# Eight-expert stages by routing: rows sent to bins by GpSimd, 23 pieces of 512 rows by indirect transfer, sums in the following stage

## The chip, the cores and the metric

One core of one Trainium2 chip runs the whole program in one launch. Times are microseconds of device time. The kernel before took 3518.36 us (median of 3 runs, 3517.84 to 3519.85).

## The reference

The input x has 16 x 256 = 4096 rows of 128 floats. Twelve residual stages follow one another, each of the form x = x + c * stage(layernorm(x)). In their order: an eight-expert layer ("ffn0"), softmax attention, "ffn0" again, a sixteen-expert layer with a capacity per expert ("ffn1"), linear attention, "ffn1" again, an eight-expert layer with a shared expert ("ffn2"), an encoder of eight layers ("att2"), "ffn2" again, a six-bit quantised linear layer ("ffn3"), blocked attention, "ffn3" again. The change is about "ffn2", cut here to what matters (c is 0.5):

```python
scores = softmax(xf @ gate_w.T); _, idx = top_k(scores + gate_b, 2)
rw = zeros((T, E)).at[arange(T)[:, None], idx].add(take_along_axis(scores, idx))   # E = 8, T = 4096
h = silu((einsum('td,edh->teh', xf, w1) + b1) * (einsum('td,edh->teh', xf, w3) + b3))  # h: 176 wide
y = einsum('te,ted->td', rw, einsum('teh,ehd->ted', h, w2) + b2)
z = silu((xf @ sw1 + sb1) * (xf @ sw3 + sb3)) @ sw2 + sb2
return y + z
```

Only two of eight experts have a weight other than zero in a row, so the sum over e has two terms.

## The kernel before

x lies in SBUF all the time as 8 chunks of 512 rows (4 tiles of 128 rows). Every stage has one function per engine (in KINDS, line 2827: PE, VectorE, ScalarE, GpSimd, SyncE), and `build` writes the stages one after another into each engine's queue; each queue is worked off in order, and semaphores tie the engines together. `x_done` counts the chunks that a stage has finished.

Layer norms are made per chunk by `ln_stats` on VectorE (lines 125 and 128), `ln_rstd` (137, 139) or `ln_shift` (148 to 154) on GpSimd, `ln_apply` on VectorE (180) or `ln_scale` on ScalarE, `ln_turn` on PE (192) and `ln_copy` on ScalarE (203).

The eight-expert stage ("ffn2") computes all experts on all rows. The nine experts' 1584 hidden columns (eight and the shared one) are cut in 13 groups of 128. For each of 8 x 13 steps PE makes a gate and an up product (lines 2147 and 2148), ScalarE adds a bias (2327), VectorE multiplies (2240), ScalarE takes the silu (2333), VectorE weighs with the routing weights (2249), which PE has spread by a bf16 product (2157), and PE adds four products into the output (2171). `finish` (2253) adds half of that to x.

The sixteen-expert stage ("ffn1") already routes. Its first part runs over the 8 chunks: the shared expert, the router, and on GpSimd eight indirect DMAs a chunk (line 1040) that send each row twice, to the bins in DRAM of its two experts. The second part runs over 16 experts of 640 rows: SyncE loads weights (1194) and rows (1200), PE turns the rows (1071), widens (1081, 1082, 1087) and narrows (1097, 1098), and SyncE stores the results (1215). The stage that follows (linear attention, or "ffn2") fetches each row's two results with eight indirect DMAs a chunk (`fetch_results`, 1236; ring of 2 chunks) and adds them to x by weight on VectorE (`combine_first` 1262, `combine_second` 1272, `combine_x` 1281) ahead of that chunk's statistics.

The quantised stage ("ffn3") scales blocks of 32 on VectorE, rounds them, multiplies them back on ScalarE (line 790, 16 activations a chunk), and turns and multiplies them on PE.

The encoder ("att2") goes through 134 steps g, in each of which every engine works on several of the 128 units (a layer of a batch of 256 rows): for instance VectorE adds a bias (2591), masks the state (2582), and takes two sets of norm statistics per step; GpSimd makes two rstd (2550, 2552).

Of the kernel before, what the change touches and what calls it, by code (L numbers as in the profile page):

```python
# [101 lines left out]
class Stage:  # L102
# [10 lines left out]
def ln_stats(k, s, i, combined=0):  # L113
# [251 lines left out]
def expert_layouts(f, rows):  # L365
    def chunks(gate, up, down, E):

        n = -(-(E + 1) * F // P)
        pad = n * P - (E + 1) * F
        g, u = (np.pad(np.concatenate(list(a), 1), ((0, 0), (0, pad))).reshape(D, n, P) for a in (gate, up))  # L370
        dn = np.pad(np.concatenate(list(down), 0), ((0, pad), (0, 0))).reshape(n, P, D).transpose(1, 0, 2)
        return np.concatenate([np.stack([g, u], 2).reshape(D, -1), dn.reshape(P, -1)], 1)

# [9 lines left out]
    def selectors(E):  # L383
        n = -(-(E + 1) * F // P)
        of = np.arange(n * P) // F
        return all_rows(np.tile(np.arange(E + 1)[:, None] == of[None, :], (3, 1)))

    def biases(a, shared):
        n = -(-(E2 + 1) * F // P)
        v = np.concatenate([a.reshape(-1), shared])  # L390
        return np.pad(v, (0, n * P - v.size)).reshape(n, P).T

    cat = lambda experts, shared: list(experts) + [shared]
    b2 = np.concatenate([f["L2_ffn_b2"], f["L2_ffn_sb2"][None]], 0)
# [8 lines left out]
        "ffn8": chunks(cat(f["L2_ffn_w1"], f["L2_ffn_sw1"]), cat(f["L2_ffn_w3"], f["L2_ffn_sw3"]),  # L403
                       cat(f["L2_ffn_w2"], f["L2_ffn_sw2"]), E2),
# [332 lines left out]
def ffn3_vector(k, s):  # L737
# [20 lines left out]
    for i in range(NC):  # L758
# [8 lines left out]
        if i + 2 < NC:  # L767
            ln_stats(k, s, i + 2)
# [2190 lines left out]
```

## Time and profile before

| | before |
|---|---|
| median of the runs | 3518.36 us |
| profiled execution: time, span | 3509.62 us, 3508.0 us |
| busy: PE, weight loads | 2986.3 us (85%), 2310.6 us (66%) |
| busy: VectorE (DVE), ScalarE (ACT), GpSimd (POOL) | 2254.8 us (64%), 1933.6 us (55%), 747.8 us (21%) |
| mean granted clock of TensorE | 0.900 |

The profile is one execution of the program on the chip. Busy time counts instructions at work on an engine; issuing, waiting and branching don't count, except that an indirect DMA on GpSimd counts while its issue occupies that engine. The granted clock is the share of full speed that the chip allowed TensorE, 1.0 or 0.5 at any time. In a list of instructions in order of time, the number in brackets is how long the engine sat idle before, with what ended it.

### The profile page before, as it was taken

What the parts mean: (1) busy time and instruction counts of PE and PEld (TensorE: products, weight loads), DVE (VectorE), ACT (ScalarE), POOL (GpSimd) and SP (SyncE); (2) the same over time, 40 slices, a digit from 0 to 9 for tenths busy, and PEclk for the clock granted to TensorE, in tenths of its full rate; (3) what the DMA queues carried; (4) which work ended last, traced back from release to release, by engine and by line L of the source; (5) the groups of instructions that cost most, each with busy time, mean ns of one, the idle gap of its engine ahead of it and who ended that gap; (6) DMA issues with size and microseconds to landing.
All of it is one profiled execution on the core that took longest, in us unless ns stands there. A gap on an engine that the chain in (4) does not pass through costs nothing. (4 is left out here: it accounts for less than half of the span.)

```text
span 3508.0 us, 77620 instructions
## 1 busy us (share of the span) xinstructions
PE 2986.3 (85%) x30067; PEld 2310.6 (66%) x30121; DVE 2254.8 (64%) x8147; ACT 1933.6 (55%) x3950; POOL 747.8 (21%) x1165
## 2 busy tenths in 40 slices
PE   6788887669696778998899999999997799958885
PEld 3466664446474555665788888888886566646775
DVE  6556647863578536665777777777776555564545
ACT  5344435334363334444788988899885444453325
POOL 3200003550744312220222222222222000010001
PEclk9689988779897889999999999999998899967776
DMA  5000000025100340000000000000000000000000
GB/s 181 1 3 3 3 3 1 16 63 150 37 16 26 87 133 13 13 13 1 1 12 1 12 12 1 12 12 12 1 1 1 1 1 1 1 1 3 4 3 25
DMA packets 78637, 76.98 MB, mean 22 GB/s; under 512 B 8385, under 2 KB 67266, under 8 KB 78146
## 3 DMA queue, kind: packets, MB, share of 16 engines
q1 hardware_dynamic: 70082, 55.23, 5.3%
q0 software_dynamic: 8192, 16.79, 1.7%
q8 instruction: 242, 3.96, 0.5%
q14 instruction: 121, 0.99, 0.1%
HBM read 45.13 MB, written 26.87 MB: 21 GB/s over the span
## 5 line engine op out<-in xcount | busy, mean ns | idle before, releaser
L2240 DVE SCALAR_TENSOR_TENSOR shared_floats<-bank,L_b,shared_floats 128x512 f32<-128x512 f32 x208 | 155.6, 748 | 240.7 <-ACT shared_floats L2327 240.2
L2327 ACT ACTIVATE shared_floats<-bank,L_b 128x512 f32<-128x512 f32 x208 | 142.9, 687 | 301.4 <-PE bank L2148 300.3
L2472 PE MATMUL bank<-layer,shared_floats 128*128 128x128 f32 x2048 | 274.8, 278 | 0.0
L1769 PE MATMUL bank<-shared_floats 32*128 32x32 f32 (+4 forms) x2048 | 218.8, 340 | 65.0 <-DVE shared_floats L1914 33.2
L2171 PEld LDWEIGHTS bank<-ffn,shared_floats 128*128 128x128 f32 x1664 | 218.0, 193 | 84.3 <-issue 68.6
L2016 ACT ACTIVATE shared_floats<-bank 128x480 f32<-128x480 f32 (+2 forms) x256 | 104.5, 460 | 303.4 <-PE bank L1790 303.1
L2764 ACT ACTIVATE shared_floats<-bank,layer 128x256 f32<-128x256 f32 x512 | 210.1, 470 | 90.4 <-PE bank L2459 90.4
L137 POOL TENSOR_SCALAR rstd<-mean_var 128x4 f32<-128x4 f32 x64 | 17.2, 269 | 1119.8 <-DVE mean_var L128 1119.5
L2472 PEld LDWEIGHTS bank<-layer,shared_floats 128*128 128x128 f32 x2048 | 253.1, 194 | 0.1
L2459 PE MATMUL bank<-shared_floats,layer 128*128 128x256 f32 x1024 | 243.6, 381 | 0.0
L1914 DVE TENSOR_REDUCE shared_floats<-bank 128x2 f32<-128x256 f32 (+3 forms) x320 | 134.7, 471 | 168.1 <-PE bank L1783 167.3
L1769 PEld LDWEIGHTS bank<-shared_floats 32*128 32x128 f32 x2048 | 168.4, 209 | 109.0 <-DVE shared_floats L1914 55.5
L192 PE MATMUL bank<-ident,xn 128*128 128x128 f32 x320 | 64.2, 334 | 204.6 <-issue 93.1
L1776 PE MATMUL bank<-shared_floats 32*128 32x32 f32 (+7 forms) x2048 | 227.1, 334 | 4.2 <-ACT shared_floats L2016 2.4
L2562 DVE TENSOR_SCALAR shared_floats<-bank,shared_floats 128x128 f32<-128x128 f32 x512 | 186.6, 406 | 57.8 <-POOL shared_floats L2552 57.8
L2171 PE MATMUL bank<-ffn,shared_floats 128*128 128x128 f32 x1664 | 221.8, 277 | 0.0
L2147 PE MATMUL bank<-xnT,ffn 128*128 128x512 f32 x416 | 216.6, 603 | 2.3
L2550 POOL TENSOR_SCALAR shared_floats<-shared_floats 128x2 f32<-128x2 f32 x256 | 57.2, 224 | 746.0 <-DVE shared_floats L2541 746.0
L2148 PE MATMUL bank<-xnT,ffn 128*128 128x512 f32 x416 | 216.2, 602 | 0.0
L2538 DVE BATCH_NORM_STATS2 shared_floats<-bank 128x6 f32<-128x128 f32 x512 | 126.1, 288 | 125.2 <-PE bank L2472 122.2
L2459 PEld LDWEIGHTS bank<-shared_floats,layer 128*128 128x128 f32 x1024 | 185.9, 192 | 20.2
L192 PEld LDWEIGHTS bank<-ident,xn 128*128 128x128 f32 x320 | 42.3, 168 | 226.2 <-issue 114.8
(311 smaller groups left out, 8495.0 us busy)
## 6 DMA issues: line engine op xcount, KB each, us to landing
shared_floats<-bins SPq DMA_DIRECT2D x32, 320.0 KB, 4.2
results<-shared_floats SPq DMA_DIRECT2D x32, 320.0 KB, 3.5
expert_weights<-in_dram_experts SPq DMA_DIRECT2D x32, 312.0 KB, 3.1
layer<-in_dram_layers SPq DMA_DIRECT2D x8, 902.0 KB, 4.5
bins<-zero SPq DMA_DIRECT2D x1, 5760.0 KB, 24.5
ffn<-in_ffn SPq DMA_DIRECT2D x1, 2496.0 KB
bins<-xn,f_bin_row POOLq DMA_INDIRECT x128, 2.2
results<-results,result_rows POOLq DMA_INDIRECT x128
```

The costliest lines, as they stand in the source:

```text
L1769: T.matmul(k.bank[4 + r % 2][:, at_a:at_a + wide_a], q_heads[rows32(r), blk * P:(blk + 1) * P], kk[rows32(r), half_a * BK + begin_a:half_a ...
L1776: T.matmul(k.bank[6 + r % 2][:, at_b:at_b + wide_b], k_heads[rows32(r), blk * P:(blk + 1) * P], q[rows32(r), half_b * BK + begin_b:half_b ...
L1914: m = V.tensor_reduce(tops[:, :].rearrange("p (r b) -> p r b", r=4)[:, r, group[0]:group[-1] + 1], bank[:, at:at + len(group) * width].rea ...
L2147: T.matmul(k.bank[2 + g % 2 * 2][:, :], gate_up[:, tile(2 * r)], xnT[:, :], start=True, stop=True)
L2148: T.matmul(k.bank[3 + g % 2 * 2][:, :], gate_up[:, tile(2 * r + 1)], xnT[:, :], start=True, stop=True).then_inc(k.sem("f2_gate_up"), 1)
L2171: m = T.matmul(to[:, tile(t)], hid[:, tile(t)], down_w[:, tile(r)], start=False, stop=(r == ROWS2 - 1), skip_group_check=True)
L2240: V.scalar_tensor_tensor(out=act[:, :], in0=k.bank[3 + g % 2 * 2][:, :], scalar=b13[:, 2 * r + 1:2 * r + 2], in1=act[:, :], op0=ALU.add, o ...
L2327: A.activation(act[:, :], k.bank[2 + g % 2 * 2][:, :], ACT.Identity, bias=b13[:, 2 * r:2 * r + 1]).then_inc(k.sem("f2_identity"), 1)
L2459: m = T.matmul(k.bank[5 + half][:, part], w["w1"][:, tile(n)], h1[:, :], start=True, stop=True)
L2472: m = T.matmul(to, hidden[:, n * S + t * P:n * S + (t + 1) * P], w["w2"][:, tile(n)], start=False, stop=(n == NF - 1), skip_group_check=True)
L2562: m = V.tensor_scalar(xn[:, tile(t)], src[:, tile(t)], mean_var[:, t * 2:t * 2 + 1], rstd[:, t:t + 1], ALU.subtract, ALU.mult)
L2764: m = A.activation(hidden[:, n * S:(n + 1) * S], k.bank[5 + half][:, part], ACT.Gelu, bias=w["c1"][:, n:n + 1])
```

## The change

The two "ffn2" stages are rewritten after the pattern of "ffn1". Their first part now runs the shared expert and the router per chunk, numbers each row within its two experts, and GpSimd sends each row twice (eight indirect DMAs a chunk) to `bins8` in DRAM, which has room for 4096 rows per expert. After the last chunk, VectorE makes a table (`choose_pieces`, a chain of some 16 small operations) that says for each of 23 pieces of 512 rows which expert it belongs to and where its rows begin; 23 is enough for any routing, and pieces that no expert needs compute with weights of zero. The second part works through the 23 pieces: GpSimd fetches a piece's weights (128 rows of 2764 bytes) and its rows (128 of 2048 bytes) by indirect DMA and stores its results by another over the same rows. Biases ride in the weights. The first part's VectorE work is that of "ffn1" without normalised weights and without capacity.

The sums are made in the stage that follows: the encoder and the first "ffn3" fetch and combine results as the linear attention does. In the encoder the fetches of a chunk are cut in halves of four DMAs, one half a step. In "ffn3" the multiplication back moves from ScalarE to one GpSimd operation of 128x512 a chunk, in both of its runs. A second tensor of zeros (18.6 MB) is written to `bins8` at the start, `bins_zeroed` is waited for at 32 in place of 16, two load semaphores are merged into one, and the weights of "ffn2" that lay in SBUF (2496 KB) shrink to those of the shared expert.

```diff
+BIASED_WIDTH = GATED_WIDTH + 3
+PIECE = CH
+PIECES = 2 * N // PIECE + E2 - 1
+ALL_PIECES = E2 * N // PIECE + E2 - 1
...
-    ln_stats(k, s, 0)
+    def statistics(i):
+        if s.after_routed:
+            name_and_combine(k, s, i)
+        ln_stats(k, s, i, s.results0 + i + 1 if s.after_routed else 0)
...
+    G = k.nc.gpsimd
+    def multiply(i):
+        n = s.c0 + i
+        xq, scale = k.sb(f"f3_xq{n % 2}", [P, CH]), k.sb(f"f3_scale{n % 2}", [P, CH // BLOCK])
+        G.wait_ge(k.sem("f3_rounded"), n + 1)
+        G.tensor_tensor(tiles(xq[:, :], BLOCK), tiles(xq[:, :], BLOCK),
+                        scale[:, :].unsqueeze(2).broadcast_to([P, CH // BLOCK, BLOCK]), ALU.mult).then_inc(k.sem("f3_scaled"), 1)
+    if s.after_routed:
+        fetch_results(k, s, 0)
+        fetch_results(k, s, 1)
+    for i in range(2):
+        ln_shift(k, s, i)
+        if s.after_routed:
+            fetch_results(k, s, i + 2)
     for i in range(NC):
-        ln_shift(k, s, i)
+        multiply(i)
+        if i + 2 < NC:
+            ln_shift(k, s, i + 2)
+        if s.after_routed and i + 4 < NC:
+            fetch_results(k, s, i + 4)
...
+    rows = ALL_PIECES * PIECE // P
+    nc.sync.dma_start(k.bins8.rearrange("(t p) d -> p t d", p=P),
+                      zero[:, :].unsqueeze(1).broadcast_to([P, rows, D])).then_inc(k.sem("bins_zeroed"), 16)
...
 def ffn2_gpsimd(k, s):
+    G = k.nc.gpsimd
+    if s.run == 0:
+        G.wait_ge(k.sem("bins_zeroed"), 32)
+    if s.after_routed:
         fetch_results(k, s, 0)
+        fetch_results(k, s, 1)
+    for i in range(3):
         ln_rstd(k, s, i)
+        if s.after_routed and i < 2:
+            fetch_results(k, s, i + 2)
+    for i in range(NC):
+        n = s.c0 + i
+        bin_row, xn = k.sb(f"f1_bin_row{n % XN_RING}", [P, K1], U32), k.xn(s.t0 + i)
+        G.wait_ge(k.sem("f1_rows"), n + 1)
+        for at in range(K1):
+            G.indirect_dma_start(k.bins8[:, :], bass.IndirectOffsetOnAxis(bin_row[:, at:at + 1], 0),
+                                 xn[:, tile(at % TPC)], None).then_inc(k.sem(f"f1_sent{n % XN_RING}"), 16)
+        if s.after_routed and i + 4 < NC:
+            fetch_results(k, s, i + 4)
+        if i + 3 < NC:
+            ln_rstd(k, s, i + 3)
+    pieces_gpsimd(k, s)
...
+def pieces_tensor(k, s):
+    T, m0 = k.nc.tensor, s.run * PIECES
+    def turn(m):
+        T.wait_ge(k.sem(f"g_in{m % W_RING}"), 32 * (m // W_RING + 1))
+        if m:
+            T.wait_ge(k.sem("g_rowsT"), m)
+        for t in range(TPC):
+            ins = T.transpose(k.bank[0][:, tile(t)], piece_buffers(k, m)["rows"][:, tile(t)], k.ident[:, :])
+        ins.then_inc(k.sem("g_turned"), 1)
+    def widen(m):
+        b, (gate, up, tails) = piece_buffers(k, m), piece_banks(k, m)
+        w, rowsT = b["w"], b["rowsT"]
+        T.wait_ge(k.sem("g_rowsT"), m + 1)
+        if m >= 2:
+            T.wait_ge(k.sem("g_hidden"), m - 1)
+        T.matmul(up[:, :], w[:, tile(1)], rowsT[:, :], start=True, stop=True)
+        T.matmul(gate[:, :], w[:, tile(0)], rowsT[:, :], start=True, stop=True).then_inc(k.sem("g_gate_up"), 1)
+        T.matmul(tails[0:TAILS, :], w[:, 2 * P:DOWN], rowsT[:, :], start=True, stop=True).then_inc(k.sem("g_gate_up"), 1)
+    def narrow(m):
+        b = piece_buffers(k, m)
+        w, hidden = b["w"], b["hidden"]
+        T.wait_ge(k.sem("g_hidden"), m + 1)
+        if m:
+            T.wait_ge(k.sem("g_out"), m)
...
+        ins.then_inc(k.sem("g_down"), 1)
+    T.wait_ge(k.sem("x_done"), s.x0 + NC)
+    T.wait_ge(k.sem("f1_carried"), s.c0 + NC)
+    turn(m0)
+    turn(m0 + 1)
+    for m in range(m0, m0 + PIECES):
+        widen(m)
+        if m + 2 < m0 + PIECES:
+            turn(m + 2)
+        if m > m0:
+            narrow(m - 1)
+    narrow(m0 + PIECES - 1)
+    T.wait_ge(k.sem("g_out"), m0 + PIECES)
...
+def pieces_vector(k, s):
+    V, m0 = k.nc.vector, s.run * PIECES
+    def multiply(m):
...
+            V.wait_ge(k.sem("g_identity"), 2 * m + part + 1)
+            V.scalar_tensor_tensor(out=hidden[part][0:rows, :], in0=gates[0:rows, :], scalar=w[0:rows, bias:bias + 1],
+                                   in1=up, op0=ALU.add, op1=ALU.mult).then_inc(k.sem("g_product"), 1)
+    def copy_out(m):
+        V.wait_ge(k.sem("g_down"), m + 1)
+        if m >= 2:
+            V.wait_ge(k.sem(f"g_stored{m % 2}"), 16 * (m // 2))
+        V.tensor_copy(piece_buffers(k, m)["out"][:, :], k.bank[2][:, :]).then_inc(k.sem("g_out"), 1)
+    for m in range(m0, m0 + PIECES):
+        multiply(m)
+        if m > m0:
+            copy_out(m - 1)
+    copy_out(m0 + PIECES - 1)
...
+def pieces_scalar(k, s):
+    A, m0 = k.nc.scalar, s.run * PIECES
+    def copy_rows(m):
+        A.wait_ge(k.sem("g_turned"), m + 1)
+        if m >= 2:
+            A.wait_ge(k.sem("g_gate_up"), 2 * (m - 1))
+        A.copy(piece_buffers(k, m)["rowsT"][:, :], k.bank[0][:, :]).then_inc(k.sem("g_rowsT"), 1)
+    def lift(m):
...
+        A.wait_ge(k.sem("g_gate_up"), 2 * m + 1)
+        A.activation(b["hidden"][0][:, :], up[:, :], ACT.Identity,
+                     bias=w[:, GATED_WIDTH + 1:GATED_WIDTH + 2]).then_inc(k.sem("g_identity"), 1)
+        A.wait_ge(k.sem("g_gate_up"), 2 * m + 2)
+        A.activation(b["up_tail"][UP_TAIL:TAILS, :], tails[UP_TAIL:TAILS, :], ACT.Identity,
+                     bias=w[UP_TAIL:TAILS, GATED_WIDTH + 2:GATED_WIDTH + 3]).then_inc(k.sem("g_identity"), 1)
+    def silu(m):
+        hidden = piece_buffers(k, m)["hidden"]
+        for part, rows in enumerate((P, F - P)):
+            A.wait_ge(k.sem("g_product"), products_before(s) + 2 * (NC + m - m0) + part + 1)
+            ins = A.activation(hidden[part][0:rows, :], hidden[part][0:rows, :], ACT.Silu)
+        ins.then_inc(k.sem("g_hidden"), 1)
+    copy_rows(m0)
+    copy_rows(m0 + 1)
+    for m in range(m0, m0 + PIECES):
+        lift(m)
+        if m + 2 < m0 + PIECES:
+            copy_rows(m + 2)
+        silu(m)
...
+def pieces_gpsimd(k, s):
+    G, m0 = k.nc.gpsimd, s.run * PIECES
+    by_fours = lambda rows: rows.rearrange("(r four) d -> r (four d)", four=TPC)
+    def fetch(m):
+        b, j = piece_buffers(k, m), m - m0
+        if j >= W_RING:
+            G.wait_ge(k.sem("g_down"), m - W_RING + 1)
+        G.indirect_dma_start(b["w"][:, :], None, k.d["dram_experts8"],
+                             bass.IndirectOffsetOnAxis(piece_index(k, "weights")[:, j:j + 1], 0)
+                             ).then_inc(k.sem(f"g_in{m % W_RING}"), 16)
+        if j >= W_RING:
+            G.wait_ge(k.sem("g_turned"), m - W_RING + 1)
+        G.indirect_dma_start(b["rows"][:, :], None, by_fours(k.bins8[:, :]),
+                             bass.IndirectOffsetOnAxis(piece_index(k, "rows")[:, j:j + 1], 0)
+                             ).then_inc(k.sem(f"g_in{m % W_RING}"), 16)
+    def store(m):
+        G.wait_ge(k.sem("g_out"), m + 1)
+        G.indirect_dma_start(by_fours(k.bins8[:, :]),
+                             bass.IndirectOffsetOnAxis(piece_index(k, "rows")[:, m - m0:m - m0 + 1], 0),
+                             piece_buffers(k, m)["out"][:, :], None).then_inc(k.sem(f"g_stored{m % 2}"), 16)
+    G.wait_ge(k.sem("g_index"), s.run + 1)
+    for slot in range(XN_RING):
+        G.wait_ge(k.sem(f"f1_sent{slot}"), 16 * K1 * ((s.c0 + NC - 1 - slot) // XN_RING + 1))
+    for m in range(m0, m0 + 3):
+        fetch(m)
+    for m in range(m0, m0 + PIECES):
+        if m + 3 < m0 + PIECES:
+            fetch(m + 3)
+        if m > m0:
+            store(m - 1)
+    store(m0 + PIECES - 1)
...
     prepare(0)
+    if s.after_routed:
+        name_result_rows(k, s, 0)
+        name_result_rows(k, s, 1)
+        name_and_combine(k, s, 0)
     for n in range(2):
         v.count(V.memset(k.sb(f"e2_kv{n}", [P, QT * KV])[:, :].rearrange("p (t n) -> p t n", t=QT)[:, :, 2 * P:KV], 1.0))
-    ln_stats(k, s, 0)
+    ln_stats(k, s, 0, s.results0 + 1 if s.after_routed else 0)
     ln_apply(k, s, 0)
+    if s.after_routed:
+        name_and_combine(k, s, 1)
     for g in range(LEAVE + 2 * NC):
         if g < 2 * NC - 2 and g % 2 == 0:
-            ln_stats(k, s, g // 2 + 1)
+            ln_stats(k, s, g // 2 + 1, s.results0 + g // 2 + 2 if s.after_routed else 0)
+        if s.after_routed and g < 2 * NC - 4 and g % 2 == 0:
+            combine_first(k, s, g // 2 + 2)
+        if s.after_routed and g < 2 * NC - 4 and g % 2:
+            combine_second(k, s, g // 2 + 2)
+            combine_x(k, s, g // 2 + 2)
+            if g // 2 + 4 < NC:
+                name_result_rows(k, s, g // 2 + 4)
...
+    if s.after_routed:
+        fetch_results(k, s, 0)
+        fetch_results(k, s, 1)
     ln_rstd(k, s, 0)
+    if s.after_routed:
+        fetch_results(k, s, 2)
+        fetch_results(k, s, 3, (0, TPC))
     for g in range(LEAVE + 2 * NC):
         if g < 2 * NC - 2 and g % 2 == 0:
             ln_rstd(k, s, g // 2 + 1)
             norm_rstd(k, "e2_xn2", g - 3)
         if 1 <= g <= U2:
             norm_rstd(k, "e2_xn1", g - 1)
+        if s.after_routed and g % 2 == 0 and g // 2 + 3 < NC:
+            fetch_results(k, s, g // 2 + 3, (TPC, K1))
+        if s.after_routed and g % 2 and g // 2 + 4 < NC:
+            fetch_results(k, s, g // 2 + 4, (0, TPC))
```

## Rows read from the trace of the kernel before

**Rows 1.** Busy time by stage: stretch, its us, busy us (instructions) by engine, clock.

```profile
650.10:760.40 110.30, 70.46 (x360) 52.52 (x360) 94.72 (x469) 34.65 (x47) 70.02 (x77) 0.73 0.11 36
...
1179.50:1292.00 112.50, 99.85 (x592) 74.64 (x592) 36.51 (x85) 47.32 (x112) 2.78 (x3) 0.94 0.47 130
1292.00:1655.90 363.90, 318.90 (x1517) 211.35 (x1544) 213.41 (x616) 161.85 (x256) 72.12 (x80) 0.95 0.06 17
1655.90:2722.10 1066.20, 1014.82 (x6720) 898.66 (x6720) 813.58 (x3195) 897.67 (x1676) 261.30 (x544) 0.98 0.02 6
2722.10:3071.10 349.00, 320.22 (x1517) 212.13 (x1544) 193.31 (x537) 161.86 (x256) 10.12 (x16) 0.97 0.00 1
3071.10:3134.30 63.20, 33.35 (x161) 29.40 (x161) 48.57 (x146) 45.19 (x169) 14.78 (x32) 0.68 0.00 1
```

**Rows 2.** Groups of instructions by line, 2760 to 3060 (busy us, mean ns, idle).

```profile
L2147 PE MATMUL bank<-xnT,ffn 128*128 128x512 f32 x190 | 98.2, 598 | 1.1
...
L2240 DVE SCALAR_TENSOR_TENSOR shared_floats<-bank,L_b,shared_floats 128x512 f32<-128x512 f32 x94 | 70.4, 749 | 112.7 <-ACT shared_floats L2327 112.5
```

**Rows 3.** Line 1040, the sends: ns min/median/max, first and last start; idle; landing.

```profile
L1040 POOL DMA_INDIRECT bins<-xn,f_bin_row x128: 952/958/1247, 668.5 to 1181.9; - x128
...
  issue: 34.1, 112
...
DMA to landing us min/median/max: 2.2/2.2/3.5
```

**Rows 4.** In order of time, fetch 0 after the sixteen experts: start, us, engine.

```profile
1293.51 0.98 POOL L1236 DMA_INDIRECT results<-results,result_rows  x1 [110.62 <-DMA results<-shared_floats]
...
1304.93 0.92 DVE L1262 TENSOR_SCALAR results<-results,routes 128x128 f32<-128x128 f32 x4 [14.83 <-DMA results<-results,result_rows]
...
1307.06 0.69 DVE L1281 TENSOR_TENSOR x<-results,x 128x512 f32<-128x512 f32 x1
```

**Rows 5.** In order of time, GpSimd at the encoder's start: one rstd.

```profile
1657.39 0.23 POOL L137 TENSOR_SCALAR rstd<-mean_var 128x4 f32<-128x4 f32 x1 [68.37 <-DVE mean_var L128]
1657.70 1.04 POOL L139 TENSOR_TENSOR rstd<-rstd,neg_half 128x4 f32<-128x4 f32 x1
```

**Rows 6.** In order of time, PE in one expert: widen, turn, next widen.

```profile
1208.66 1.02 PE L1081 MATMUL bank<-shared_floats,expert_weights 128*128 128x512 f32 x2
...
1211.90 0.71 PE L1071 MATMUL bank<-ident,shared_floats 128*128 128x128 f32 x5
...
1214.68 0.59 PE L1081 MATMUL bank<-shared_floats,expert_weights 128*128 128x512 f32 x1
```

**Rows 7.** DMA issues: line, count, KB each, median us to landing.

```profile
shared_floats<-bins SPq DMA_DIRECT2D x32, 320.0 KB, 4.2
...
expert_weights<-in_dram_experts SPq DMA_DIRECT2D x32, 312.0 KB, 3.1
```

**Rows 8.** In order of time, the experts' start: first row load, first narrow's end.

```profile
1184.19 2.08 SPq L1200 DMA_DIRECT2D shared_floats<-bins  x4
...
1202.42 0.39 PE L1098 MATMUL bank<-expert_weights,shared_floats 128*128 128x128 f32 x2
```

**Rows 9.** In order of time, the first quantised stage: ScalarE's multiply, GpSimd's shift.

```profile
3080.48 3.50 ACT L790 ACTIVATE shared_floats<-shared_floats 128x32 f32<-128x32 f32 x16 [0.18 <-DVE shared_floats L704]
...
3081.72 0.23 POOL L148 TENSOR_SCALAR rstd<-mean_var 128x4 f32<-128x4 f32 x1 [3.10 <-DVE mean_var L128]
...
3083.57 0.41 POOL L154 TENSOR_SCALAR shift<-shift 128x4 f32<-128x4 f32 x1
```

**Rows 10.** Groups by line and shape: a two-input operation on GpSimd.

```profile
L650 POOL TENSOR_TENSOR shared_floats<-shared_floats 128x256 f32<-128x256 f32 x32 | 23.2, 724 | 44.1 <-ACT shared_floats L610 43.9
```

**Rows 11.** In order of time, VectorE in the encoder: the first state masked.

```profile
1667.77 0.29 DVE L2582 TENSOR_TENSOR shared_floats<-bank,own_head 128x128 f32<-128x128 f32 x1
```

**Rows 12.** In order of time, GpSimd in a step of the encoder.

```profile
1805.04 0.71 POOL L2552 TENSOR_TENSOR shared_floats<-shared_floats,neg_half 128x2 f32<-128x2 f32 x1
1811.26 0.23 POOL L2550 TENSOR_SCALAR shared_floats<-shared_floats 128x2 f32<-128x2 f32 x1 [5.51 <-DVE shared_floats L2541]
```

More of the change, by code:

```diff
@@ L381, in all_rows, with biased @@
         return np.pad(a, ((0, P - a.shape[0]), (0, 0)))
[L383 to L394, printed above, removed]
+    def biased(gate, up, down, b_gate, b_up, b_down):
+        w = np.concatenate([gated(gate, up, down), np.zeros((P, 3))], 1)
+        w[UP_TAIL, DOWN + P:DOWN + 2 * P] = b_down
+        w[:, GATED_WIDTH], w[:, GATED_WIDTH + 1] = b_gate[:P], b_up[:P]
+        w[0:F - P, GATED_WIDTH + 2], w[UP_TAIL:TAILS, GATED_WIDTH + 2] = b_gate[P:], b_up[P:]
+        return w
     out = {
@@ new lines, in logits, with widen @@
+        router_logits(k, "f1", E2, k.w["L2_gateT"][:, :], k.xnT(s.t0 + i))
+    def widen(i):
+        n, xnT = s.c0 + i, k.xnT(s.t0 + i)
+        if n:
+            T.wait_ge(k.sem("f1_hidden0"), n)
+        for part in range(2):
+            m = T.matmul(k.bank[3 + part][:, :], w[:, tile(part)], xnT[:, :], start=True, stop=True)
+        m.then_inc(k.sem("f1_gate_up"), 1)
+        if n:
+            T.wait_ge(k.sem("f1_hidden1"), n)
+        T.matmul(k.bank[5][0:TAILS, :], w[:, 2 * P:DOWN], xnT[:, :], start=True, stop=True).then_inc(k.sem("f1_gate_up"), 1)
@@ L2305, in ffn2_scalar @@
-def ffn2_scalar(k, s):
-    A, b13 = k.nc.scalar, k.w["L2_b13"]
-    total, at0 = NC * ROWS2, s.c0 * ROWS2
-    partsT, full = k.sb("f2_partsT", [P, CH], BF16), k.sb("f2_parts_f32", [P, CH])
-    def copy_parts(i):
+    apply(0)
+    statistics(1)
+    route(0)
+    statistics(2)
+    for i in range(NC):
+        n = s.c0 + i
+        place(i)
+        multiply(i)
+        if i + 1 < NC:
+            route(i + 1)
+        if i + 3 < NC:
+            statistics(i + 3)
+        V.wait_ge(k.sem("f1_shared"), n + 1)
+        V.scalar_tensor_tensor(out=k.chunk(i), in0=k.bank[7][:, :], scalar=0.5, in1=k.chunk(i),
+                               op0=ALU.mult, op1=ALU.add).then_inc(k.sem("x_done"), 1)
@@ L2897, in build @@
     for kind in EVERY[names[0]:names[1]]:
-        stages.append(Stage(kind, len(stages), runs.get(kind, 0), ln0, t0, max(runs.get("ffn1", 0) - 1, 0) * NC))
-        stages[-1].after_ffn1 = len(stages) > 1 and stages[-2].kind == "ffn1"
+        stages.append(Stage(kind, len(stages), runs.get(kind, 0), ln0, t0, (runs.get("ffn1", 0), runs.get("ffn2", 0)),
+                            stages[-1].kind if stages else None))
         runs[kind] = runs.get(kind, 0) + 1
```

475 lines of the change are left out of this document (238 added, 237 removed).

## Prediction

> **What bounds the kernel now.** I read the time by stages first, cut at each stage's last write of x [rows 1]. The two eight-expert stages ("ffn2") take 363.9 us (from 1292.0) and 349.0 us (from 2722.1), a fifth of the span, and PE is busy for 318.9 and 320.2 of it. Second, the groups of instructions inside the later one [rows 2]: the gate matmul (L2147) sits idle 1.1 us in 300, VectorE's product (L2240) waits 112.7 us for others. So these stages are bound by PE doing every expert on every row, and that work is what the change takes away. Third, the sixteen-expert stage, which already routes: 110.3 us of shared work at a granted clock of 0.73, then 112.5 us of experts at 0.94 [rows 1]. It is the model for what the new stages become. Last, GpSimd's queue (the sends and the fetches), since the change puts most of its new work there [rows 3, 4].
>
> **What it removes.** 349.0 us after the encoder, 362.4 us after the sixteen experts (1655.9 less 1293.5, where the first fetch of results starts) [rows 1, 4].
>
> **Unit costs.** An indirect DMA holds GpSimd 0.958 us and the next follows 0.304 later (34.1/112): 1.26 [rows 3], eight 10.1. Eight fetches of 64 KB were read 11.42 us after the first began [rows 4]: less 7 x 1.26, a gather is read 2.6 after its issue begins. A scatter lands after 2.2 [rows 3]. A layer-norm rstd is 1.35 (1657.39 to 1658.74) [rows 5]. An expert of 640 rows takes PE 6.02 (1208.66 to 1214.68), its turn and narrow 2.78 (from 1211.90) [rows 6]; a piece of 512 is four fifths: 4.8, of which turn and narrow 2.2, widen 2.6.
>
> **The pieces.** If PE set the pace, 23 would cost 110 us. It does not. From the fifth on, a piece's weights may be fetched only when the piece four before has been narrowed, because the ring has four slots; PE's own order then puts one widen (2.6) between that narrow and the turn that needs the data. Behind the waiting weight fetch on GpSimd stand that piece's row fetch and the store of the last piece. So one loop closes over two engines: wake 0.3 (taken like the gap between issues [rows 3]), weight issue 1.26, rows from issue to reader, turn and narrow 2.2, end of the last matmul 0.2. Rows of 262 KB are not in the trace: below stands the 64 KB gather with 2.6 [rows 4], above the 320 KB load of 512-byte rows with 4.2, and nearest in form, long rows of 312 KB, 3.1 [rows 7]. I take 3.2. Period 7.2, range 6.5 to 8.2; 19 pieces are gated so. The ramp to the first narrow is the experts' 18.6 (1184.19 to 1202.81) [rows 8]; its first load comes 1.3 later here, four fifths of the work give that back. The tail is two widens, three narrows, the last chain of lift, product and silu, copy, store and landing: 17.5. One phase: 18.6 + 19 x 7.2 + 17.5 = 173. VectorE's two products (0.75 each [rows 2]) and copy and ScalarE's five operations lie inside the period. The next stage's first fetch waits for the last two stores, and with it the rstds queued behind it; the store's landing is in the tail.
>
> As the Trainium skill has it ("DMA: Bandwidth & Descriptors", Anatomy of one DMA — SWDGE (gpsimd) path), such a DMA takes 2.0 us and its bytes at 436 GB/s. By that the rows take 2.6, a period is 6.6 and the sum below falls by 38 x 0.6 = 23 us; the trace agrees with it for the scatter's 2.2, not for the gather's 2.6, where it gives 2.15.
>
> **Later run (after the encoder).** The first send comes 18.4 us into the stage, as in the sixteen-expert one (668.5 less 650.1) [rows 1, 3]. Per chunk GpSimd has eight sends and a rstd, 11.7; VectorE, which was busy 94.7 of 110.3 us there [rows 1], has eleven small operations fewer a chunk (normalising and clipping), so GpSimd leads. 18.4 + 5 x 11.7 + 2 x 10.4 + 11.0 (last eight, landed) = 109. The piece table (some 16 small VectorE operations, about 4 us) lies beside the last sends. 109 + 173 = 282 against 349: **-67**.
>
> **First quantised stage.** It took 63.2 us with VectorE busy 48.6, 6.1 a chunk [rows 1]; the combine adds 2.8 (1304.93 to 1307.75) [rows 4]. GpSimd now has a fetch of 10.1, a shift of 2.3 (3081.72 to 3083.98) [rows 9] and the multiply moved from ScalarE: 128x512, unseen, between the 0.72 of half the size [rows 10] and twice that; I take 1.45. That is 13.8 a chunk for the four chunks whose fetch lies in the loop. Two fetches 20.2, two shifts and two fetches 24.4, four cycles 55.2, then 22 for the chain of the last chunk (combine and statistics, shift, scaling, rounding, multiply, turn, product): 122. Nothing hides it: **+59**.
>
> **Earlier run (after sixteen experts).** GpSimd has both jobs: fetches 0 and 1, three rstd and fetches 2 and 3, 45.4 to the first send; four cycles of 10.1 + 10.1 + 1.4; then 11.5, 20.4, 11.0: 175. With 173 the stage ends 348 us after 1293.5, at 1641: **-15**.
>
> **Encoder start.** Before, VectorE masks the first state at 1667.8, 11.9 us into the stage [rows 11]. Now fetches 0 and 1 go ahead of the first rstd (21.5), chunk 2's fetch (31.6) and its landing (33) stand before the first bias in VectorE's order, the second rstd waits behind half a fetch (38), then apply and combine: 41 us, **+29**. In the steps that follow a half fetch takes 5.0 of the 5.51 us for which GpSimd waits in a step (1805.75 to 1811.26) [rows 12]: it just fits, where no rstd of a chunk comes too. VectorE gets 1.4 more in each of some 12 steps; the encoder's PE is busy 1014.8 of 1066.2 [rows 1], so I take 0.8 of that as late: **+10** (0 to +22).
>
> **Last quantised stage.** GpSimd's multiply replaces 16 activations of 3.50 us [rows 9] on the chain to the product; VectorE no longer waits there (6.1 against 63.2/8): **-4** (-6 to +6). The Trainium skill ("SBUF — State Buffer", Who interferes with whom) has GpSimd and a VectorE operation of two SBUF inputs exclude each other; by it 8 x 1.45 us could come back here, +8 in place of -4. No row shows the pair.
>
> **At nothing.** The second zeroing (18.6 MB) runs during the first stages, far ahead of its first use at 668.5 [rows 3]; the smaller weights were never waited for; two memsets more stand before the first statistics.
>
> **Sum.** -67 + 59 - 15 + 29 + 10 - 4 = **+12 us**. The profiled execution took 3509.6 us (span 3508.0), the median of the runs 3518.4; 8.7 apart, which I carry over: **3530 us**. About 0.2% (7 us) is what a measurement of this kernel can tell from no change.
>
> **Rivals.**
> (a) *Long rows land as fast as short ones.* This is the faster side: 2.6 us in place of 3.2, period 6.6, -23: 3507. The sign turns at a period of 6.9; under 6.7 the change is faster by over 0.2%. For it: the scatter's 2.2 for the same queue [rows 3]; against it: hardware loads of 312 and 320 KB at 3.1 and 4.2 [rows 7]. 22%.
> (b) *The combines are absorbed and the fetches run ahead* in the encoder and the quantised stage, or the gate on the ring is not felt at all and PE sets the pace at 4.8 (-91: 3439). The first alone gives -25: 3505. Against it: in-order queues and a one-widen lead. 13% together, 6% for the second.
> (c) *PE drops to its lower clock in the loop.* PE is idle 2.4 of 7.2 us; the shared stage with similar holes was granted 0.73 (a mix of 1.2 and 2.4 GHz), the dense experts 0.94 [rows 1]. At 1.2 GHz turn and narrow add 2.2 to a period; in half of them that is 38 x 1.1 = +42: 3572. 15%.
> (d) *GpSimd's issue grows with the row.* All issues in the trace move 512-byte rows; at double the time for the piece's long rows a period is 9.1: +72: 3602; in proportion to the bytes far more. 10%.
> Forecast as it stands: 40%.
>
> **Numbers.** The range leaves out the ungated case of (b), the upper part of (d) and the far ends of the others: 3485 to 3600. Faster: most of (a), (b) and the low end of the forecast, 0.32; within 0.2%: 0.15; slower 0.53.
>
> **What would show it.** In the changed kernel: the turn (transposes from the piece's rows) waiting for a DMA some 2 us in each piece; GpSimd's weight fetch waiting for PE; narrow to narrow near 7.2 us; GpSimd, not VectorE, ending the waits in the shared part after the sixteen experts and in the first quantised stage; mask of the first state some 41 us after the first fetch. I am wrong if pieces come every 5 us (PE-bound), if a long-row issue on GpSimd is not near 1 us, or if PE's granted clock in the pieces is under 0.8.

## The result, and the profile after

The changed kernel takes 3563.6 us (3550.3 to 3578.1), the kernel before 3514.4 (3506.9 to 3519.9) in runs on the same chips: ratio 1.0141, interval 1.0121 to 1.0162, so about 49 us slower. The profiled execution took 3561.4 us with a span of 3560.1, 52.1 more than before. The forecast was 12 us slower: the right way, and a quarter of the size.

First the time by stages: the stretch, its length, then busy us (instructions) of PE, PEld, VectorE, ScalarE, GpSimd, then the granted clock. They answer to [rows 1]. The two eight-expert stages stand in two lines each, shared part and pieces, cut where the first piece is fetched.

```profile
1293.91:1471.12 177.21, 69.63 (x360) 53.45 (x360) 98.36 (x469) 47.74 (x64) 134.47 (x144) 0.63 0.18 55
1471.12:1662.27 191.15, 130.24 (x598) 87.47 (x598) 50.71 (x73) 71.53 (x115) 66.89 (x69) 0.90 0.33 102
1662.27:2768.85 1106.58, 1016.23 (x6720) 898.93 (x6720) 834.88 (x3270) 899.30 (x1676) 327.92 (x608) 0.97 0.03 10
2768.85:2880.55 111.70, 69.24 (x360) 51.90 (x360) 78.88 (x398) 47.19 (x64) 72.67 (x81) 0.71 0.11 38
2880.55:3071.56 191.01, 130.41 (x598) 86.72 (x598) 50.51 (x71) 71.53 (x115) 66.88 (x70) 0.90 0.33 102
3071.56:3193.40 121.84, 33.82 (x161) 30.02 (x161) 73.06 (x224) 18.05 (x41) 86.89 (x104) 0.61 0.13 35
...
3501.92:3557.77 55.85, 29.91 (x160) 26.27 (x160) 45.69 (x136) 17.88 (x40) 24.54 (x40) 0.72 0.12 33
```

| part | before | after | difference | forecast |
|---|---|---|---|---|
| eight experts, earlier run | 362.4 | 177.2 + 191.2 | +6 | 175 + 173: -15 |
| encoder | 1066.2 | 1106.6 | +40 | +39 |
| eight experts, later run | 349.0 | 111.7 + 191.0 | -46 | 109 + 173: -67 |
| first quantised stage | 63.2 | 121.8 | +59 | +59 |
| attention behind it | 306.1 | 308.5 | +2 | 0 |
| last quantised stage | 65.3 | 55.9 | -9.5 | -4 |

One term is off: the pieces, 191 us instead of 173, in both runs. That is 36 of the 40 us by which the sum missed.

Next, in order of time, one loop of the pieces, twice: weight issue, row issue, turn, narrow, next weight issue.

```profile
2964.15 0.97 POOL L2555 DMA_INDIRECT expert_weights<-in_dram_experts,piece_weights  x1 [4.21 <-PE bank L2462]
2965.42 0.95 POOL L2560 DMA_INDIRECT shared_floats<-bins,piece_rows  x1 [0.30 <-issue]
2966.68 1.00 POOL L2566 DMA_INDIRECT bins<-shared_floats,piece_rows  x1 [0.30 <-issue]
2968.99 0.66 PE L2440 MATMUL bank<-ident,shared_floats 128*128 128x128 f32 x4 [2.54 <-DMA shared_floats<-bins,piece_rows]
2969.48 0.39 PE L2460 MATMUL bank<-expert_weights,shared_floats 128*128 128x128 f32 x2
...
2970.03 0.64 PE L2460 MATMUL bank<-expert_weights,shared_floats 128*128 128x128 f32 x2
...
2973.07 0.96 POOL L2555 DMA_INDIRECT expert_weights<-in_dram_experts,piece_weights  x1 [5.39 <-PE bank L2462]
2974.33 0.95 POOL L2560 DMA_INDIRECT shared_floats<-bins,piece_rows  x1 [0.30 <-issue]
```

The loop is the one of the prediction: GpSimd's weight fetch waits for narrow (the 4.21 and 5.39 us end with L2462), the rows go behind it, and the turn waits 2.54 us for their DMA. Two things are longer than I had them. From the start of the row issue to the turn it is 3.57 us here, 3.43 to 4.07 over all gated pieces (mean 3.74), not 3.2. And in the second loop a pair of narrow matmuls takes 0.64 in place of 0.39: TensorE is at its lower clock there, half of full speed. The window over these matmuls, columns as above:

```profile
2970.00:2973.00 3.00, 3.00 (x15) 2.93 (x14) 0.17 (x1) 1.42 (x3) 0.00 (x0) 0.50 0.00 0
```

From one weight issue to the next, 21 of 36 gated periods take 7.4 to 7.9 us and 15 take 8.8 to 9.4; the mean is 8.27. All three of GpSimd's long-row issues hold it for 0.94 to 1.00 us, as most of the short ones of [rows 3] did (median 0.958).

### The profile page after: what moved, and what is told of

It is laid out like the page before. It is cut to its first block and busy times, and to the rows that moved or that the text cites. A ratio compares the mean times of both kernels' runs of the same rounds, so it can differ in the third digit from the quotient of the medians.

```text
span 3560.1 us, 75251 instructions
## 1 busy us (share of the span) xinstructions
PE 2751.0 (77%) x28949; PEld 2170.5 (61%) x28949; DVE 2172.9 (61%) x8167; ACT 1796.0 (50%) x3540; POOL 1156.9 (32%) x1575
## 5 line engine op out<-in xcount | busy, mean ns | idle before, releaser
L202 PEld LDWEIGHTS bank<-ident,xn 128*128 128x128 f32 x320 | 46.5, 181 | 311.9 <-DVE xn L190 180.5
L1793 PEld LDWEIGHTS bank<-shared_floats 32*128 32x128 f32 x2048 | 171.7, 214 | 104.1 <-DVE shared_floats L1938 54.8
L1260 POOL DMA_INDIRECT results<-results,result_rows x128 | 124.3, 971 | 258.7 <-DVE result_rows L1269 110.8
L2765 POOL TENSOR_TENSOR shared_floats<-shared_floats,neg_half 128x2 f32<-128x2 f32 x256 | 183.9, 718 | 21.3
L1800 PEld LDWEIGHTS bank<-shared_floats 32*128 32x128 f32 x2048 | 178.4, 214 | 8.0 <-issue 4.0
L1061 POOL DMA_INDIRECT bins<-xn,f_bin_row x128 | 126.8, 990 | 54.0 <-issue 34.1
## 6 DMA issues: line engine op xcount, KB each, us to landing
bins<-zero SPq DMA_DIRECT2D x1, 18176.0 KB, 86.7
```

What stands on the lines that cost most here:

```text
L1061: G.indirect_dma_start(k.bins[:, :], bass.IndirectOffsetOnAxis(bin_row[:, at:at + 1], 0), xn[:, tile(at % TPC)], None).then_inc(k.sem(f"f1 ...
L1260: G.indirect_dma_start(to, None, k.results[:, :] if s.before == "ffn1" else k.bins8[:, :], bass.IndirectOffsetOnAxis(rows[:, at:at + 1], 0 ...
L1793: T.matmul(k.bank[4 + r % 2][:, at_a:at_a + wide_a], q_heads[rows32(r), blk * P:(blk + 1) * P], kk[rows32(r), half_a * BK + begin_a:half_a ...
L1800: T.matmul(k.bank[6 + r % 2][:, at_b:at_b + wide_b], k_heads[rows32(r), blk * P:(blk + 1) * P], q[rows32(r), half_b * BK + begin_b:half_b ...
L2765: G.tensor_tensor(rstd[:, :], rstd[:, :], k.neg_half[:, 0:QT], ALU.pow).then_inc(k.sem(f"{name}_rstd"), 1)
```

## Experiments

All nine are the changed kernel with an edit, but for the multiplication alone. The listings are shortened; `...` stands for what is left out. A difference to the changed kernel is taken through the ratios to the kernel before (3511 us in these runs).

**Filler ahead of the turn's wait.** Is the long period the lower clock, and does that come from TensorE's idle time?

```diff
-        T.wait_ge(k.sem(f"g_in{m % W_RING}"), 32 * (m // W_RING + 1))
         if m:
             T.wait_ge(k.sem("g_rowsT"), m)
+        if m - m0 >= W_RING:
+            for _ in range(2):
+                T.matmul(k.bank[0][:, :], k.w["shared8"][:, 0:P], k.w["shared8"][:, 0:PIECE], start=True, stop=True)
+        T.wait_ge(k.sem(f"g_in{m % W_RING}"), 32 * (m // W_RING + 1))
```

> The changed kernel, with two 128x512 matmuls on constant data (0.86 us each at the full clock in the piece phase) put ahead of TensorE's wait for a gated piece's rows. They write the bank that the transposes then overwrite, so they only fill 1.7 us of a wait of 2.4 to 2.7 us. In the changed kernel the gated periods are of two kinds, about 7.65 us and about 9.0 us, the second kind with narrow matmuls of 0.63 instead of 0.39 us. Theory 1 (the longer periods come from the lower clock, and that from the idle time of the turn wait): the 9.0 us periods vanish, all are 7.6 to 7.8, each piece phase shrinks by some 11 us from 191 to 180, the kernel by 22 us to about 27 us above the kernel before. Theory 2 (the longer periods have another cause, such as a slower landing in every second piece, or the clock does not follow TensorE's work here): the periods stay of two kinds and the time is that of the changed kernel, some 49 us above the kernel before, within 5.

Ratio 1.0082 (1.0052 to 1.0112), 29 us above the kernel before. The windows of its two piece phases, columns as above:

```profile
1471.00:1651.30 180.30, 149.76 (x674) 89.93 (x674) 50.70 (x73) 71.49 (x115) 66.69 (x69) 0.97 0.35 108
2876.12:3056.80 180.68, 150.32 (x674) 90.08 (x674) 50.49 (x71) 71.50 (x115) 66.69 (x69) 0.96 0.35 108
```

In order of time, a row issue, the filler (L2440 in this kernel) and the turn behind it:

```profile
2965.43 0.95 POOL L2563 DMA_INDIRECT shared_floats<-bins,piece_rows  x1 [0.30 <-issue]
2966.30 1.88 PE L2440 MATMUL bank<-shared 128*128 128x512 f32 x4
...
2969.04 0.66 PE L2443 MATMUL bank<-ident,shared_floats 128*128 128x128 f32 x4 [0.86 <-DMA shared_floats<-bins,piece_rows]
```

Theory 1 holds. More work on TensorE made the kernel faster: the clock went from 0.90 to 0.97, every gated period is 7.4 to 7.9 us (mean 7.72), a phase is 180.5 instead of 191. The rows land as late as before (3.73). So the lower clock is 0.55 us of a mean period; 7.72 is the loop at the full clock.

**Rows ahead of weights, same wait.** What makes the rows late?

```diff
         if j >= W_RING:
             G.wait_ge(k.sem("g_down"), m - W_RING + 1)
-        ... weight fetch
+        ... row fetch, on semaphores of its own
-        ... row fetch
+        ... weight fetch; turn waits for the rows, widen for the weights
```

The rows' own semaphores are made room for by counting four others of the pieces on those of the sixteen experts (`e_down` for `g_down`, and so on), here and in the three other edits of these fetches.

> The changed kernel with the rows of a gated piece fetched ahead of its weights, both still behind the same wait for narrow, on semaphores of their own: turn waits for the rows alone, widen for the weights. The weight issue (0.97 + 0.30 us) leaves the loop. Theory 1 (the rows land late because the weight fetch of 354 KB is in front of them): from the start of the row issue to the first transpose 2.6 to 3.2 us instead of 3.7, period 5.3 to 5.9 in full clock, about -66 to -87 us against the changed kernel. Rival (rows of 2 KB take 3.7 us by themselves): 3.6 to 3.8 again, period 6.4 in full clock, -47 us (-35 to -60, by what becomes of the lower clock), so about level with the kernel before.

Ratio 0.9925 (0.9896 to 0.9953): 26 us below the kernel before, 76 below the changed one. A piece's weights are 128 rows of 627 floats, 321 KB: 2508 bytes a row, not the 2764 that the section on the change gives and from which the expectation has its 354 KB. In order of time, one loop:

```profile
2911.19 0.96 POOL L2558 DMA_INDIRECT shared_floats<-bins,piece_rows  x1 [2.64 <-PE bank L2463]
2912.46 0.95 POOL L2561 DMA_INDIRECT expert_weights<-in_dram_experts,piece_weights  x1 [0.30 <-issue]
...
2914.59 0.66 PE L2440 MATMUL bank<-ident,shared_floats 128*128 128x128 f32 x4 [1.10 <-DMA shared_floats<-bins,piece_rows]
```

From row issue to turn it is 3.40 here, 3.36 in the mean: neither theory's number, but between them. The period is 6.09. Against 8.27 that is 2.18 less, which the parts give within 0.01: 1.27 for the weight issue, 0.37 for rows without weights ahead of them, and 0.55 for the clock, which stays up by itself with the shorter wait (1.10 in place of 2.54; granted 0.96 in both phases).

The same loop cut in two, columns as above; the last two are the busy share of the DMA engines and GB/s:

```profile
2911.19:2912.90 1.71, 1.71 (x5) 0.73 (x4) 0.46 (x1) 0.17 (x1) 1.41 (x2) 1.00 0.00 0
2912.90:2914.15 1.25, 0.59 (x2) 0.00 (x0) 0.70 (x1) 1.14 (x2) 0.95 (x2) 1.00 0.74 210
```

For 1.71 us from the start of the row issue nothing moves; then 1.25 us at 210 GB/s are 262 KB, the rows and nothing else. So these rows have the DMA engines to themselves.

**Rows with no weights behind them.** As the last, but the weights go out only when the piece's rows have been turned.

```diff
+        if j >= W_RING:
+            G.wait_ge(k.sem("g_turned"), m + 1)
         ... weight fetch
```

> The rows-first kernel with one wait more on GpSimd: a gated piece's weight fetch is issued only when that piece's rows have been transposed, so that neither the weights nor the store of the last piece is in the rings beside the rows. Theory 1 (what is left of the landing, 3.35 us from the start of the issue to the first transpose in the rows-first kernel against 2.6 for a gather of 512-byte rows, is the length of the rows themselves): 3.2 to 3.4 again, the period 6.0 to 6.4, the time that of the rows-first kernel within 10 us. Theory 2 (the weights that follow share the rings with the rows): 2.6 to 3.0, the period 5.4 to 5.9 unless the later weights are then what widen waits for.

Ratio 1.0008 (0.9997 to 1.0020), so 29 us slower than rows first, not within 10. The edit does not leave the rows alone as meant: the weights and the store now go out ahead of them, by 2.56 and 1.31 us. In order of time, from turn to turn:

```profile
2921.28 0.66 PE L2440 MATMUL bank<-ident,shared_floats 128*128 128x128 f32 x4 [1.75 <-DMA shared_floats<-bins,piece_rows]
...
2922.21 0.94 POOL L2563 DMA_INDIRECT expert_weights<-in_dram_experts,piece_weights  x1 [3.26 <-PE bank L2440]
2923.46 1.00 POOL L2569 DMA_INDIRECT bins<-shared_floats,piece_rows  x1 [0.31 <-issue]
...
2924.77 0.96 POOL L2558 DMA_INDIRECT shared_floats<-bins,piece_rows  x1 [0.30 <-issue]
...
2928.19 0.66 PE L2440 MATMUL bank<-ident,shared_floats 128*128 128x128 f32 x4 [1.89 <-DMA shared_floats<-bins,piece_rows]
```

On the landing Theory 1 holds but for 0.03: 3.42 here, 3.43 in the mean. Rows of 2 KB take some 3.4 us with or without weights behind them; that they take it alone is shown by the two windows of the last experiment, not by this one. The period I had wrong: the added wait puts weight issue and store between one turn and the next row fetch, and 0.93 + 1.25 + 1.31 + 3.42 = 6.91 is a loop of its own (mean 6.97).

**Narrow ahead of the turn.** Does the gate set the period?

```diff
         widen(m)
+        if m > m0:
+            narrow(m - 1)
         if m + 2 < m0 + PIECES:
             turn(m + 2)
-        if m > m0:
-            narrow(m - 1)
...
         lift(m)
+        silu(m)
         if m + 2 < m0 + PIECES:
             copy_rows(m + 2)
-        silu(m)
```

> The changed kernel with TensorE's order inside a piece changed: narrow(m-1) now stands ahead of turn(m+2), and on ScalarE silu(m) ahead of copy_rows(m+2). The narrow matmuls that free a weight buffer then no longer stand behind the wait for the next rows. Theory 1 (the period of the piece phase is the loop narrow, wake, two issues, landing, turn, narrow): the loop spreads over more than one piece, and the period falls to what TensorE does per piece, 0.7 + 2.55 + 1.8 = 5.0, at most 5.7 if narrow waits for silu; 19 gated pieces a run, twice, at 8.3 - 5.4 = 2.9 give -110 (-95 to -125), so 45 to 75 us below the kernel before. Rival (the period is set by what GpSimd's queue and the DMA rings can carry, not by the gate): the period stays above 7.2, and the kernel stays above the kernel before.

Ratio 0.9819 (0.9791 to 0.9847): 64 us below the kernel before, 113 below the changed one, as Theory 1 has it. The period is 4.8 to 6.1, mean 5.18. The edit moves an operation on ScalarE too; the two moves were not run apart.

**Rows free of the wait.** The row fetch stands ahead of the wait for narrow; the weights stay behind it.

```diff
+        if j >= W_RING:
+            G.wait_ge(k.sem("g_turned"), m - W_RING + 1)
+        ... row fetch
         if j >= W_RING:
             G.wait_ge(k.sem("g_down"), m - W_RING + 1)
         ... weight fetch
```

> As the rows-first kernel, but the row fetch also leaves the wait for narrow: it waits only for the transposes of the piece four before, which are long done. Only the weights stay behind narrow, and widen waits for them two pieces later. Theory 1 (the gate acts through the wait of the transposes for the rows): no wait of the transposes is left, period 5.0 to 5.7 as with narrow first, -95 to -125 us against the changed kernel, and the two kernels agree within 15 us. Rival (weights are late as well): widen waits for the weights, and the period stays between 6 and 7.5.

Ratio 0.9774 (0.9747 to 0.9801): 79 us below the kernel before, 129 below the changed one, and 16 below narrow first, each a little more than Theory 1 gave. The window of its earlier piece phase, columns as above:

```profile
1469.95:1594.45 124.50, 113.67 (x598) 77.19 (x598) 50.70 (x73) 71.55 (x115) 66.77 (x69) 0.95 0.51 157
```

In order of time, one row issue and two turns:

```profile
2890.71 0.97 POOL L2556 DMA_INDIRECT shared_floats<-bins,piece_rows  x1 [0.30 <-issue]
...
2895.10 0.60 PE L2440 MATMUL bank<-ident,shared_floats 128*128 128x128 f32 x4
...
2899.90 0.60 PE L2440 MATMUL bank<-ident,shared_floats 128*128 128x128 f32 x4
```

No wait stands behind these turns, and 36 gated periods are 4.80 to 4.92: PE's own work, the 4.8 of the prediction's unit costs. PE is busy 113.7 of 124.5 us. With the same bytes through the same queue a phase is 125 instead of 191, so neither GpSimd's issues nor the rings were the limit.

**The multiplication alone,** in the kernel before:

```diff
-        multiply(i)                  # ScalarE: 16 activations
+        multiply(i)                  # GpSimd: one tensor_tensor, then ln_shift(i + 2)
```

> The kernel before with one part of the change alone: the multiplication in both ffn3 stages moves from 16 activations on ScalarE (3.50 us) to one GpSimd operation. Theory 1 (the multiplication sits in the loop of a chunk, ScalarE, TensorE, ScalarE, and takes some 1.1 us on GpSimd, as in the changed kernel): the last ffn3 falls from 65.3 us to about 56, as it did in the changed kernel, and the first ffn3 too, from 63.2 to 54: -19 us (-15 to -22). Rival (the -9.5 us in the last ffn3 of the changed kernel comes from something else, such as the earlier stages): nothing, within 4 us.

Ratio 0.9951 (0.9934 to 0.9968), -17 us. The first quantised stage took 55.0 us (63.2 before), the last 54.5 (65.3). The group by line of the last stage, with mean ns and idle time:

```profile
L805 POOL TENSOR_TENSOR shared_floats<-shared_floats 128x512 f32<-128x512 f32 x8 | 8.4, 1047 | 21.6 <-DVE shared_floats L704 21.6
```

Theory 1 holds: the gain is this edit's, in both stages where GpSimd has no fetches.

**The first quantised stage's multiplication back on ScalarE.**

```diff
+        if s.after_routed:
+            multiply(i)              # ScalarE, in the first quantised stage alone
```

> The changed kernel with the multiplication of the first ffn3 alone back on ScalarE (16 activations); in the last ffn3 it stays on GpSimd. Theory 1 (GpSimd sets the first ffn3: 8 fetches of 1.27, 1.9 of shift, 1.1 of multiplication and the gaps make the 13.8 us of a chunk): 1.1 to 1.3 us less in each chunk, the stage 112 to 114 instead of 121.8 us, the kernel -8 to -10. Rival (the chunk's loop over VectorE, ScalarE and TensorE sets it): the 2.4 us that ScalarE takes longer come on top, the stage 122 to 141.

Ratio 1.0171 (1.0142 to 1.0200), not to be told from the changed kernel's; the stage took 123.1 us (121.8), within the rival's range. Yet in the changed kernel GpSimd waits for no other engine in these chunks:

```profile
3129.76 0.94 POOL L1260 DMA_INDIRECT results<-bins,result_rows  x1 [0.30 <-issue]
3130.73 1.06 POOL L812 TENSOR_TENSOR shared_floats<-shared_floats 128x512 f32<-128x512 f32 x1
3131.87 0.23 POOL L158 TENSOR_SCALAR rstd<-mean_var 128x4 f32<-128x4 f32 x1
...
3134.39 1.07 POOL L1260 DMA_INDIRECT results<-bins,result_rows  x1 [0.44 <-issue]
...
3144.52 1.06 POOL L812 TENSOR_TENSOR shared_floats<-shared_floats 128x512 f32<-128x512 f32 x1
```

3144.52 less 3130.73 is the 13.8 us of a chunk. With ScalarE it fell to 12.6 in the mean of the four chunks with a fetch in the loop, so GpSimd does set these (-4.9 us). But the last three chunks have no fetch, and ScalarE's 3.50 us are back in their loop: 6.8 us each, where the changed kernel took 4.8, 5.7 and 3.5 (+6.4). What the loop gains the tail gives back. I had priced the loop only, so each theory has one part of the stage.

**Another order at the encoder's start.**

```diff
         fetch_results(k, s, 0)
-        fetch_results(k, s, 1)
+        fetch_results(k, s, 1, (0, TPC))
     ln_rstd(k, s, 0)
-        fetch_results(k, s, 2)
-        fetch_results(k, s, 3, (0, TPC))
+        fetch_results(k, s, 1, (TPC, K1))
+        fetch_results(k, s, 2)
...                                      # fetch 3's half: behind the second rstd
-            combine_first(k, s, g // 2 + 2)        # VectorE: head of an even step
+            combine_first(k, s, g // 2 + 2)        # its end
```

> The changed kernel with another order at the start of the later encoder: GpSimd computes the first rstd after half of the second fetch instead of after all of it, and the rstd of the second chunk ahead of the half fetch that stood before it; on VectorE the first half of a chunk's sum stands at the end of an even step instead of at its head, behind the work of the unit. Theory 1 (the 41 us from the first fetch to the first masked state are the order of GpSimd's fetches and of VectorE's sums): the first masked state comes at 28 to 33 us, and the stage shrinks by 8 to 12 us, from 1106.6 to about 1096. Rival (the fetches themselves set the start and the first steps; what is gained at the start is lost in the steps, which wait for later chunks): the first masked state may come earlier, the stage is unchanged within 3 us.

Ratio 1.0163 (1.0134 to 1.0192), unchanged; the first masked state came 37.5 us after the first fetch (41.0), the stage took 1104.0 (1106.6). The stage is the rival's, unchanged within 3 us. In order of time, what stands ahead of that mask:

```profile
1694.40 0.25 POOL L147 TENSOR_SCALAR rstd<-mean_var 128x4 f32<-128x4 f32 x1
...
1695.81 1.32 DVE L190 TENSOR_SCALAR xn<-x,mean_var,rstd 128x128 f32<-128x128 f32 x4 [3.31 <-POOL rstd L149]
1699.67 0.28 DVE L2795 TENSOR_TENSOR shared_floats<-bank,own_head 128x128 f32<-128x128 f32 x1
```

Here the second rstd begins as the last of 24 fetch issues ends, and the mask stands behind it on VectorE: 24 x 1.27 + 1.35 is most of the 37.5. So the start is mostly GpSimd's queue. VectorE's order was changed in the same run, and what it is worth alone is not shown.

**All three edits together.**

> The changed kernel with three edits together: rows of a piece fetched free of the wait for narrow (-128 us by its run alone), the other order at the encoder's start, and the multiplication of the first ffn3 on ScalarE. If the three lie in separate stages and add up: 128 + 10 + 9 = 147 us below the changed kernel, some 98 us (90 to 105) below the kernel before. If the encoder's order gives nothing, some 88; if both smaller edits give nothing, 79.

Ratio 0.9777 (0.9747 to 0.9807), 78 us below the kernel before: as rows free of the wait alone. The two smaller edits add nothing, as their own runs had it.

## Why the prediction was wrong

**The size failed in one term, the period of a gated piece:** 7.2 forecast, 8.27 measured, 1.07 for each of its 19 pieces = 20 us a phase, less 2 in ramp and tail. The parts of the period, by the runs:

| part | forecast | measured |
|---|---|---|
| wake and weight issue | 1.56 | 1.54 |
| rows, issue to reader | 3.2 | 3.73 to 3.74: 3.36 to 3.43 the long rows, 0.3 to 0.4 the weights ahead of them |
| turn, narrow, end | 2.4 | 2.45 at the full clock |
| lower clock | 0 | 0.55 in the mean, 1.4 in 15 of 36 periods |

The step on the landing took 3.2 from between 2.6 and 4.2 [rows 4, 7]. The lower bound came from rows a quarter as long, and the 3.1 that I leaned on from a load that goes out first. The upper bound did have large transfers ahead on its queue. From the kernel before, in order of time, the weight load of 3.1, a store and the row load of 4.2:

```profile
1202.83 0.34 SPq L1194 DMA_DIRECT2D expert_weights<-in_dram_experts  x1
1203.45 0.83 SPq L1215 DMA_DIRECT2D results<-shared_floats  x1
1204.33 0.53 SPq L1200 DMA_DIRECT2D shared_floats<-bins  x1
```

So the rows stood to the weights as in the 4.2, though those are rows of 512 bytes, and I took a value beside the 3.1. It lay inside the bounds, but every 0.1 us in the loop was worth 3.8 us.

The step on the clock was rival (c), and it was no alternative to the forecast: it came on top of it. I priced it at 2.2 in half of the periods; it was 1.4 in 15 of 36, as only part of a loop fell into it (in the one shown above the transposes and the first narrow matmuls were still fast). My test for it, a granted clock under 0.8 over the phase, missed it: the mean was 0.90 and the dips lay on the path.

**What was right.** The mechanism: the gate, PE's order and the row wait close the loop; two edits that open it end at 4.8 and 5.2, and one that shortens it at 6.1. Rival (b)'s ungated 4.8 was the right price of a kernel that was one reordering away. Rival (d) fell: an issue is 0.94 to 1.00 for 262 and 321 KB. Rival (a) fell: 3.36 with nothing ahead, not 2.6. By the Trainium skill ("DMA: Bandwidth & Descriptors", Anatomy of one DMA — SWDGE (gpsimd) path) these bytes were estimated at 2.6; the measurement decides, and it is 0.8 over that. The shared parts took 177.2 and 111.7 against 175 and 109; in the earlier one GpSimd was busy, with the gaps between its issues, nearly all the time. The first quantised stage and the encoder were met within 2 us, the first mask at 41.0 for 41. The split of the encoder's +39 into 29 and 10 holds at its first part (1703.29 less 1662.27, against the 11.9 of [rows 11]); its second, 11, was not tested.

The second zeroing was free as forecast: it took 86.7 us, ended long before the first send [rows 3], and the stages ahead of the first change end as before (1293.91 for 1293.51).

```profile
bins<-zero SPq DMA_DIRECT2D x1, 18176.0 KB, 86.7
```

**The last quantised stage** gave -9.5 for -4: GpSimd's operation took 1.05 us where I had 1.45 (the size twice that of [rows 10] cost 1.45 times), and a chunk 5.96 where the kernel before mostly took 6.3 to 6.7. By the Trainium skill ("SBUF — State Buffer", Who interferes with whom) the prediction estimated a loss of 8 from mutual exclusion with VectorE's operations of two SBUF inputs. The loss did not come, but this is no test of the exclusion: the multiplication starts as VectorE's last rounding ends, and runs beside statistics and sums that are not of that kind (they read one tile, or a second from `bank`, which lies in PSUM). Where such operations do meet, some take longer. In order of time, the small last step of GpSimd's shift alone, a multiplication beside statistics, and that step beside a VectorE product; then, in the first quantised stage, a VectorE sum beside GpSimd's small operations, which cost it nothing, and one with a multiplication beside it:

```profile
3504.92 0.24 POOL L164 TENSOR_SCALAR shift<-shift 128x4 f32<-128x4 f32 x1
...
3516.49 0.86 DVE L135 BATCH_NORM_STATS2 stats<-x 128x6 f32<-128x128 f32 x4
3516.66 1.05 POOL L812 TENSOR_TENSOR shared_floats<-shared_floats 128x512 f32<-128x512 f32 x1 [1.91 <-DVE shared_floats L703]
...
3519.47 0.69 DVE L689 TENSOR_TENSOR shared_floats<-shared_floats 128x512 f32<-128x512 f32 x1
3519.58 0.68 POOL L164 TENSOR_SCALAR shift<-shift 128x4 f32<-128x4 f32 x1
```

```profile
3160.87 1.14 DVE L1296 SCALAR_TENSOR_TENSOR results<-results,routes 128x128 f32<-128x128 f32 x4
...
3174.73 1.93 DVE L1296 SCALAR_TENSOR_TENSOR results<-results,routes 128x128 f32<-128x128 f32 x4
3175.44 1.07 POOL L812 TENSOR_TENSOR shared_floats<-shared_floats 128x512 f32<-128x512 f32 x1
```

What this costs the kernel, no run shows.

## What to carry to other kernels

Where a ring gates a fetch, look what the consumer does between the operation that frees a slot and the one that needs the fetch, and which fetches truly need the freed slot: here the rows did not, and moving their fetch ahead of the wait was worth 129 us without a byte less or a buffer more. In a loop that closes over two engines each tenth of a microsecond counts once for every turn, so bound a landing by transfers of the same form with the same traffic ahead. A stall on TensorE can cost more than its length where the clock falls in it, here 1.4 us more in 15 of 36 periods; price the lower clock as a surcharge on a gated loop, not as a rival to it.

## What the runs showed of the hardware

- Two matmuls of waste in each stall raised the granted clock of the piece phases from 0.90 to 0.97 and 0.96, and made the kernel 21 us faster than the changed one.
- Without filler, the granted clock of a piece phase was 0.90 with turn waits of about 2.5 us, and 0.96 with waits of about 1.1 us (rows first).
- With rows first, a gather of 128 rows of 2 KB moved nothing for 1.71 us from the start of its issue, then its 262 KB in 1.25 us, in the loop shown; the reader began 3.36 us after that start in the mean of all.
- GpSimd's hold for an indirect DMA does not grow with the row: 0.958 us in the median for rows of 512 bytes [rows 3], 0.94 to 1.00 for 2 KB and 2.5 KB.
- A multiplication of 128x512 on GpSimd took 1.05 us, against 3.50 for 16 activations on ScalarE [rows 9].
